# The gates of a recurrence kept in PSUM, between a sigmoid on ScalarE and a gated sum on VectorE

### What is the reference?

```python
def step(h, z_t):
    gate = jax.nn.sigmoid(h @ Wh.T + z_t @ Wz.T + b)
    h_new = jnp.tanh(h * leak + gate * z_t)
    return (h_new, h_new)
_, hs = jax.lax.scan(step, h_t, jnp.swapaxes(z, 0, 1))
```

### What was edited?

The tile `gate` (128 x 64 fp32, in SBUF) goes away. `step_gate(j)` gives 128 x 32 fp32 words at the start of bank 6 for half 0 and bank 7 for half 1; the sigmoid writes every second word there and the scan reads them as its first operand. The zeros between them are set once for each bank. A product of the set-up that used bank 6 goes to bank 5.

```diff
-        gate = scan.take(K * B * 2).rearrange("p (c w) -> p c w", w=2)
...
+        def step_gate(j):
+            return banks[6 + j][:, 0:2 * HC].rearrange("p (c w) -> p c w", w=2)
+
...
-                    ins = nc.tensor.matmul(banks[6][:, ic * B * E:(ic + 1) * B * E],
+                    ins = nc.tensor.matmul(banks[5][:, ic * B * E:(ic + 1) * B * E],
...
-                    nc.scalar.activation(gate[:, j * HC:(j + 1) * HC, 1].rearrange("p (k b) -> p k b", b=B),
+                    nc.scalar.activation(step_gate(j)[:, :, 1].rearrange("p (k b) -> p k b", b=B),
                                          pre(par, j, s), ACT.Sigmoid,
                                          scale=unscale).then_inc(gate_ready, 1)
...
                     v.tensor_tensor_scan(step_v(j).rearrange("p c w -> p (c w)"),
-                                         gate[:, c, :].rearrange("p c w -> p (c w)"),
+                                         step_gate(j).rearrange("p c w -> p (c w)"),
                                          zl[par][:, s, c, :].rearrange("p c w -> p (c w)"), 0.0,
                                          ALU.mult, ALU.add).then_inc(v_ready, 1)
...
-            chain(v.memset(gate, 0.0))
+            for j in range(2):
+                ins = v.memset(step_gate(j), 0.0)
+            chain(ins)
...
-                ins = v.tensor_copy(route_sb[:, ic, :], banks[6][:, ic * B * E:(ic + 1) * B * E])
+                ins = v.tensor_copy(route_sb[:, ic, :], banks[5][:, ic * B * E:(ic + 1) * B * E])
```

### What did one profiled run look like?

The page is one execution under the profiler, slowest core; times in us unless marked ns, Lnnn a source line. Parts: engine busy times, 40 slices in busy tenths (PEclk is TensorE's granted clock), DMA queues, the critical chain, the costliest instruction groups (busy, mean ns, idle before and its releaser), DMA issues.

```text
span 3648.3 us, 170133 instructions
## 1 busy us (share of the span) xinstructions
PE 3428.2 (94%) x69009; PEld 2424.8 (66%) x69009; DVE 2322.4 (64%) x9218; ACT 1671.5 (46%) x7881; POOL 225.3 (6%) x183
## 2 busy tenths in 40 slices
PE   7999999999999999999999935999999999999999
PEld 6899999999999999999845522444444444444444
DVE  6666666666666666666566677666666666666561
ACT  2555555555555555555567723323323333323230
POOL 1000000000000000000000000111111111010101
PEclk9999999999999999999999967999999999999999
DMA  2000000000000000000035422232222222222211
GB/s 83 11 9 10 9 10 10 9 10 9 10 9 9 10 9 10 9 10 10 17 130 180 173 105 73 73 81 67 75 69 72 72 70 72 69 75 67 76 55 24
DMA packets 118171, 177.86 MB, mean 49 GB/s; under 512 B 75305, under 2 KB 75305, under 8 KB 109234
## 3 DMA queue, kind: packets, MB, share of 16 engines
q1 hardware_dynamic: 99378, 126.25, 9.8%
q0 software_dynamic: 18688, 50.34, 6.5%
HBM read 126.20 MB, written 50.35 MB: 48 GB/s over the span
## 4 chain that ended last, share of the span: by engine, by line
PE 85%; ACT 5%; DVE 5%; issue 3%; DMA 2%; DVEq 0%; ACTq 0%; POOLq 0%; SPq 0%; POOL 0%
PE bank L522 39%; PE bank L685 18%; PE bank L667 18%; PE bank L564 5%; PE bank L609 3%; ACT arena L814 3%; ACT arena L820 1%; DMA arena<-x_feat_dram 1%; PE bank L633 1%; PE bank L582 1%; DVE arena L1412 1%; DVE arena L1492 0%; PE bank L622 0%; PE bank L641 0%; ACT arena L982 0%
## 5 line engine op out<-in xcount | busy, mean ns | idle before, releaser
L522 PE MATMUL bank<-arena 128*128 128x32 f16 x49152 | 1405.2, 177 | 52.7 <-ACT arena L820 3.1
L522 PEld LDWEIGHTS bank<-arena 128*128 128x128 f16 x49152 | 1302.8, 96 | 173.0 <-ACT arena L820 123.1
L1078 DVE TENSOR_TENSOR_SCAN bank<-arena 128x32 f32<-128x32 f32 x2048 | 477.4, 233 | 522.7 <-ACT arena L814 511.2
L685 PE MATMUL bank<-arena 128*128 128x512 f16 x3072 | 677.9, 380 | 2.2 <-DVE arena L1526 2.2
L667 PE MATMUL bank<-arena 128*128 128x512 f16 x3072 | 670.6, 380 | 4.1 <-issue 4.1
L814 ACT ACTIVATE arena<-bank 128x16 f32<-128x16 f32 x2048 | 382.5, 187 | 634.9 <-PE bank L522 634.3
L667 PEld LDWEIGHTS bank<-arena 128*128 128x128 f16 x3072 | 298.4, 97 | 369.3 <-issue 10.8
L685 PEld LDWEIGHTS bank<-arena 128*128 128x128 f16 x3072 | 296.0, 97 | 359.2 <-issue 5.2
L564 PE MATMUL bank<-arena 128*128 128x64 bf16 x10240 | 464.8, 192 | 0.2 <-issue 0.2
L1086 DVE TENSOR_TENSOR arena<-arena 128x16 f16<-128x16 f32 x2048 | 360.8, 176 | 137.6 <-ACT arena L824 0.5
L820 ACT ACTIVATE arena<-bank 128x16 f16<-128x16 f32 x2048 | 378.9, 185 | 141.0 <-DVE bank L1078 0.6
(11 more groups left out here) (204 smaller groups left out, 2277.5 us busy)
## 6 DMA issues: line engine op xcount, KB each, us to landing
arena<-fc_t_dram SPq DMA_DIRECT2D x64, 1024.0 KB, 9.2
arena<-x_scan_dram SPq DMA_DIRECT2D x128, 128.0 KB, 2.2
arena<-x_feat_dram POOLq DMA_DIRECT2D x16, 1024.0 KB, 6.7
out_dram<-arena SPq DMA_DIRECT2D x64, 256.0 KB, 2.1
xn_rows<-arena SPq DMA_DIRECT2D x64, 256.0 KB, 2.1
arena<-d_dram SPq DMA_DIRECT2D x1, 2048.0 KB, 8.5
arena<-fc_b_dram SPq DMA_DIRECT2D x8, 256.0 KB, 9.7
arena<-wh_t_dram SPq DMA_DIRECT2D x1, 1024.0 KB
```

Source lines behind the costliest of these rows:

```text
L522: ins = nc.tensor.matmul(step_sums(par, m, s), w[:, k, m * P:(m + 1) * P], step_states(h, k), start=False, stop=False, skip_group_check=True)
L685: ins = nc.tensor.matmul(banks[2 + c % 2][:, :], mid[:, a, f, c * P:(c + 1) * P], fc2_hl[:, b, f, :], start=(f == 0 and (a, b) == (0, 0)), ...
L1078: v.tensor_tensor_scan(step_v(j).rearrange("p c w -> p (c w)"), gate[:, c, :].rearrange("p c w -> p (c w)"), zl[par][:, s, c, :].rearrange ...
```

### How long did it take before?

| what | before |
|---|---|
| median of 3 executions | 3647.01 us (3646.74 to 3648.18) |
| the profiled execution | 3650.16 us, span 3648.3 us, mean granted clock 0.978 |
| TensorE busy | 3428.2 us, 94% of the span |
| VectorE, ScalarE busy | 2322.4 us (64%), 1671.5 us (46%) |
| 200 to 1800 us (recurrence): TensorE, VectorE, ScalarE busy | 1556.18, 1005.30, 913.58 of 1600.00 us |
| there: TensorE's weight loads waiting for the fp16 tanh (L820) | 108.5 us in 629 waits |
| there: sigmoid (L814) waiting for TensorE | 558.8 us in 1730 waits |

### What did the forecast say?

TensorE, busy for nearly all of each 1.73 us step, waits for the first half's fp16 tanh; 5 to 7 ns less in each of 1024 steps, about 6 us, gave 3641 us, 8 in 10 between 3622 and 3652.

### Did it help?

The edit hardly moved the run time (-0.25%).

| | before | after |
|---|---|---|
| median | 3648.11 us (3644.85 to 3649.98, 12 executions) | 3638.59 us (3636.09 to 3642.49, 12 executions) |
| ratio | | 0.9975, 95% interval 0.9966 to 0.9984 |
| span of the profiled execution, mean granted clock | 3648.3 us, 0.978 | 3637.2 us, 0.979 |

A forecast was written before the change was run, and what follows sets the result against it.

The forecast's parts named there:

- only part of the sigmoid's gain would count: First half's tanh: ScalarE's order holds it behind the second half's sigmoid, both ways tied within about 10 ns.
- 5 to 7 ns per step, about 6 us: Expected gain at the first half's tanh, against 31 us if all 30 ns of the sigmoid counted.
- About 30 ns less for a write to PSUM: Sigmoid on ScalarE: estimated saving per write, from reads taking 598 ns from PSUM and 631 ns from SBUF.
- The gated sum pays nothing for reading PSUM: VectorE's scan: no extra price for PSUM, from about 2.08 ns an element and 164 ns fixed.
- The way to a slower kernel: Gated sum reading and writing PSUM takes some 50 ns longer, giving about 3667 us; chance of slower 0.12.
- The second half's chain has slack, and the later stages are untouched: Second half's sigmoid, sum and tanh, and stages after the recurrence: claimed not to change the time; no size given.

### Why was the prediction right, and what it had too small?

**The main cause.** The first half's sigmoid writes PSUM in 168 ns instead of 187, so the first half's gated sum starts 19 ns earlier, and the fp16 tanh for which TensorE waits no longer waits for that sum (in 98 of 104 steps read from the trace). The step fell from 1733.3 to 1724.1 ns and the time from 3648.11 to 3638.59 us. With the first half's gate alone in PSUM the kernel took 3639.33 us against 3648.72 before it, the whole gain; with the second half's alone it took 3648.56 us, none of it.

**That only part of the sigmoid's gain would count: right.** The prediction held that ScalarE's order caps the gain, because the second half's sigmoid stands ahead of the tanh. Both ways to the tanh were nearly tied before: the sum's way was the later one by some 5 ns (the tanh started 85.5 ns behind the second sigmoid, and 80 ns wherever the sum was out of the way). Leaving half of the columns out of the first sum makes it 33 ns shorter: in the changed kernel that moved the step by less than 1 ns, and in the kernel before, with its gate in SBUF, it gave 3637.18 us, a gain of 11.5 us where 33 ns a step would be 34.

**5 to 7 ns per step, about 6 us: too small; 9.2 ns were measured.** The term sized the earlier start of the tanh, and for that it was right: 5.0 ns on the mean (85.5 to 80.5). It left out that the tanh itself gets shorter once its input is ready when its turn comes. From the tanh's start to TensorE's weight load it was 236.4 ns before and 231.5 after, 4.9 ns less. Single instructions of the changed kernel show it; first the first half's tanh in a step in which it follows its neighbour without a wait for the sum, then the second half's in the same step, which waits for its sum (duration ns min/median/max, start):

```profile
L822 ACT ACTIVATE arena<-bank x1: 181/181/181, 1001.6 to 1001.6; 128x16 f16<-128x16 f32 x1
```

```profile
L822 ACT ACTIVATE arena<-bank x1: 184/184/184, 1002.0 to 1002.0; 128x16 f16<-128x16 f32 x1
```

Before, the first half's tanh waited for the sum as well:

```profile
L820 ACT ACTIVATE arena<-bank x1: 185/185/185, 1001.6 to 1001.6; 128x16 f16<-128x16 f32 x1
```

The changed kernel also has a few steps in which the first half's own tanh still waits, because the sum starts late; this is one:

```profile
L822 ACT ACTIVATE arena<-bank x1: 184/184/184, 1044.7 to 1044.7; 128x16 f16<-128x16 f32 x1
```

Of its 104 steps, the 98 without that wait have a tanh of 180 or 181 ns and the weight load 231.2 ns after its start on the mean; the six with it have 184 or 185 ns and 235.5. So the shorter tanh goes with the missing wait, step by step within one kernel. Why an instruction that waited takes longer is not shown.

So the gain has two halves, 5.0 ns of earlier start and 4.9 ns from start to weights, and the forecast had the first. The other kernels bear the second out: the distance from start to weights is 230 to 232 ns in all four whose first sum is early (the changed one, the one with the first half's gate alone in PSUM, and the two with half of the first sum left out), and 236 to 237 in the two where the tanh waits for it. The stated range, 3622 to 3652 us, also held the old time, so that the measured time lies in it says little for the mechanism; the experiments do.

**About 30 ns less for a write to PSUM: the direction right, the size 19 to 20 ns.** It was guessed from two reads of different functions, and that a write follows a read was not known, so the direction was in part luck. Since the gain was capped well below, the error cost little: 33 ns off the same chain brought 2 us more than the change did. The Trainium skill, page "ScalarE: Activation LUTs", section "Step-by-step: what each stage is for", says that ScalarE writes PSUM with lower latency than SBUF, and gives no figure there; the trace agrees, with 168 against 188 ns for the same shape in one kernel.

**The gated sum pays nothing for reading PSUM: right, but its working did not show it.** The sum took 231 ns after and 233 before. The way to a slower kernel that the prediction named, a sum some 50 ns longer (a price that no row gave), did not occur. The working behind it drew one line through two scans, a 512-word one on SBUF alone and the 32-word one that writes PSUM; a price for PSUM would have gone into the fixed part unseen. The kernels with the cut sum fill the gap: 200 ns for 16 words and 233 for 32, both written to PSUM, put 512 words at about 1220 ns (an estimate), and the scan on SBUF alone took 1227.

**The second half's chain has slack, and the later stages are untouched: right.** The second half's sigmoid went from 186 to 168 ns with its gate alone in PSUM, and the step stayed at 1733 ns. From the last step's first sigmoid to the end, the profiled executions took 1821.7 us before and 1820.1 after.

### What carries over to other kernels?

Where two paths meet at one instruction, shortening one of them is worth only what it lags behind the other, here some 5 ns of the 19, plus what the instruction itself saves by finding its input ready, here as much again. An engine's own order counts as such a path: the instruction ahead of it in the queue may wait for something quite different. A quick way to size a path is to time a kernel that leaves some of its work out: with the first sum 33 ns shorter a step fell by 11 ns in the kernel before and by less than 1 in the changed one, so nothing more was left to win on that path. Waits that a profile puts down to one instruction can shrink by more than the time does (here by 28.9 us for a gain of 9.5), so a gain is better read from the length of the step.

### What did the runs show of the hardware?

- Into PSUM a 128 x 16 fp32 sigmoid took 168 ns, into SBUF 186 to 188 ns; in the kernel with the first half's gate alone in PSUM the two stand side by side, with 168 and 188.
- Which memory VectorE's scan takes its first operand from made no difference beyond 2 to 3 ns (231 to 232 ns from PSUM, 233 to 234 from SBUF, for 32 words); 16 words fewer saved 33 ns.
- The fp16 tanh of 128 x 16 that follows its neighbour at once started 80 ns behind it and took 179 to 181 ns on the mean of a kernel, where the same one, waiting for a semaphore, took 184 to 186 ns. Behind the tanh that had not waited, the next activation started after 64 ns rather than 80, but took 193 ns rather than 180; why is open.
